# A causal attention kernel: the triangle of a diagonal unit moved from two matmuls to one product on VectorE

### What does this kernel compute?

```python
k = jnp.einsum('bkhl,ld->bkhd', k_lat, wk_up)
v = jnp.einsum('bkhl,ld->bkhd', v_lat, wv_up)
scores = jnp.einsum('bqhrd,bkhd->bhrqk', q, k) * scale
causal = jnp.tril(jnp.ones((Tq, Tq), dtype=bool))
scores = jnp.where(causal, scores, jnp.finfo(scores.dtype).min)
probs = jax.nn.softmax(scores, axis=-1)
y = jnp.einsum('bhrqk,bkhd->bqhrd', probs, v)
...
x = x + ga * attention(h)
h = layernorm(x) * (1 + cb) + sb
x = x + gb * (shared_expert(h) + routed_experts(h))
```

### What does the change do?

The constant `masked` holds ones and zeros in place of 0 and -30000. The two matmuls that added it are gone. VectorE gets a function `triangle(u)`: for a diagonal unit it waits for the exponential and multiplies the first 128 columns of both heads in `pT` by `masked`, in place. It runs at the list's item `("u", u+1)`, ahead of the pieces behind that item; the values of a diagonal unit wait for it instead of for the exponential. The weight load into the page of `masked` waits for the last triangle.

```diff
--- before.py
+++ after.py
@@ -339,7 +339,7 @@
     ob_np[64:96, 4, 4:8] = 1.0
     ob_np = ob_np.reshape(128, 40)
     d_ident32 = nc.inline_tensor(np.eye(128, dtype=np.float32), name="c_ident32")
-    d_mask = nc.inline_tensor(np.where(jj >= ii, 0.0, -30000.0).astype(np.float32).astype(bf), name="c_mask")
+    d_mask = nc.inline_tensor(np.where(jj >= ii, 1.0, 0.0).astype(np.float32).astype(bf), name="c_mask")
     d_ob = nc.inline_tensor(ob_np.astype(bf), name="c_ob")
     d_identb = nc.inline_tensor(np.eye(128, dtype=np.float32).astype(bf), name="c_identb")
     d_iota = nc.inline_tensor(jj.astype(np.float32).astype(bf), name="c_iota")
@@ -524,6 +524,7 @@
         v_st, v_hT, v_proj = sem("v_st"), sem("v_hT"), sem("v_proj")
         v_k2, v_knm, v_q2, v_kvb = sem("v_k2"), sem("v_knm"), sem("v_q2"), sem("v_kvb")
         v_z, v_x1, v_xr, v_h2 = sem("v_z"), sem("v_x1"), sem("v_xr"), sem("v_h2")
+        v_msk = sem("v_msk")
         v_mv, v_ln, v_lg = sem("v_mv"), sem("v_ln"), sem("v_lg")
         v_sub, v_top, v_hot, v_tab = sem("v_sub"), sem("v_top"), sem("v_hot"), sem("v_tab")
         v_slot, v_col = sem("v_slot"), sem("v_col")
@@ -733,8 +734,10 @@
                             gpsimd.wait_ge(p_proj, 6 * ((k - 16) // 2 + 1))
                     elif k == 0:
                         gpsimd.wait_ge(p_xt, 6)
-                    elif k in (1, 9):
+                    elif k == 1:
                         gpsimd.wait_ge(p_s, NU)
+                    elif k == 9:
+                        gpsimd.wait_ge(v_msk, 4 * 16)
                     elif k == 2:
                         gpsimd.wait_ge(d_y[k], 16 * Y_USES[k])
                     elif k == 3:
@@ -981,10 +984,6 @@
                         rows = slice(64 * hh, 64 * hh + 64)
                         t = pe.matmul(dst, k_aug[rows, 128 * j:128 * (j + 1)], q_aug[rows, c % 2, q0:q0 + w],
                                       start=True, stop=True)
-                    if j >= 4 * c:
-                        for hh in range(2):
-                            t = pe.matmul(sp[u % 2][:, hh, 0:128], identb[:], masked[:], start=False, stop=True,
-                                          skip_group_check=True)
                     t.then_inc(p_s, 1)
                     for hh in range(2):
                         freed[2 * (u % 2) + hh] = (a_exp, u + 1)
@@ -995,7 +994,10 @@
                     lo, w = unit_span(u)
                     zb = 4 + p % 2
                     o = lo - 512 * c
-                    pe.wait_ge(a_exp, u + 1)
+                    if j >= 4 * c:
+                        pe.wait_ge(v_msk, 16 * c + 4 * p + j - 4 * c + 1)
+                    else:
+                        pe.wait_ge(a_exp, u + 1)
                     if j == 0:
                         claim(zb)
                     for n in range(4):
@@ -1339,6 +1341,18 @@
                     vec.wait_ge(v_knm, 2 * c + 1)
                     vec.reduce_max(knm[:, 1, c:c + 1], knm[:, 0, 0:c + 1], axis=AX).then_inc(v_knm, 1)
 
+                def triangle(u):
+
+                    c, p, j = UNITS[u]
+                    if j < 4 * c:
+                        return
+                    vec.wait_ge(a_exp, u + 1)
+                    if u == 0:
+                        vec.wait_ge(d_const, 80)
+                    block = pT[:, u % 4, :, 0:128]
+                    vec.tensor_tensor(block, block, masked[:, None, :].to_broadcast([128, 2, 128]),
+                                      ALU.mult).then_inc(v_msk, 1)
+
                 def divide(c, p):
 
                     vec.wait_ge(a_rd, 4 * c + p + 1)
@@ -1563,6 +1577,10 @@
                         q_square(n)
                     elif kind == "kn":
                         k_norm(n)
+                    elif kind == "u" and n:
+                        triangle(n - 1)
+                    elif kind == "pv" and n == NU - 2:
+                        triangle(NU - 1)
                     elif kind == "nz":
                         divide(n, item[2])
                     elif kind == "out":
```

### What does the profiler show before the change?

One profiled execution on the slowest core, in us unless ns is written; L12 is line 12 of the kernel. 1 busy time (PEld: TensorE's weight loads), 2 busy tenths in 40 slices (PEclk: granted clock), 3 DMA queues, 4 the chain that ended last, 5 costly groups with the idle time before them and its releaser, 6 DMA issues.

```text
span 786.5 us, 14527 instructions; the slowest of 8 cores (772.9 to 786.5 us)
## 1 busy us (share of the span) xinstructions
PE 604.9 (77%) x4067; PEld 281.6 (36%) x4067; DVE 383.4 (49%) x588; ACT 324.2 (41%) x428; POOL 263.4 (33%) x248
## 2 busy tenths in 40 slices
PE   0428777788887788763894999699888899989891
PEld 0425323232232223220342445245344455445440
DVE  4556396854347589670582465333322333333231
ACT  0242444655777568662332333133223233333230
POOL 3001452250000113140010024235665676666554
PEclk9958686995899889795798999899999999999996
DMA  9999569999803878769559587989999888888876
GB/s 221 233 312 322 109 156 224 245 217 214 240 1 86 224 224 211 213 176 207 138 158 214 140 230 217 203 171 159 158 129 138 141 133 124 133 132 121 108 103 85
DMA packets 51176, 137.04 MB, mean 174 GB/s; under 512 B 6912, under 2 KB 7392, under 8 KB 51104
## 3 DMA queue, kind: packets, MB, share of 16 engines
q0 software_dynamic: 26752, 62.42, 52.0%
q1 hardware_dynamic: 23040, 73.41, 28.6%
q10 hardware_dynamic: 1312, 0.28, 0.2%
HBM read 128.47 MB, written 39.32 MB: 213 GB/s over the span
## 4 chain that ended last, share of the span: by engine, by line
DMA 39%; PE 25%; issue 14%; DVE 12%; ACT 5%; POOL 2%; SPq 1%; ACTq 1%; DVEq 1%; POOLq 0%
DMA y<-yb,idx_s 24%; PE sp L982 4%; PE sp L1085 3%; DMA xg<-h_rows 3%; PE ps L1003 3%; DMA wm<-wmod 3%; DMA h_rows<-h_rows 3%; PE ps L939 3%; DVE acc L1234 2%; DMA xg<-h_rows,idx_g 2%; PE ps L1085 2%; ACT pT L1676 2%; DMA identb<-c_identb 2%; DVE xw L1356 1%; DVE lnt L1374 1%
## 5 line engine op out<-in xcount | busy, mean ns | idle before, releaser
L1676 ACT ACTIVATE pT<-sp 128x1024 bf16<-128x1024 f32 (+3 forms) x160 | 138.8, 896 | 83.8 <-PE sp L986 42.7
L1089 PE MATMUL sp<-w_q,xT 128*128 x624 | 151.1, 386 | 5.2 <-issue 3.6
L808 POOL DMA_INDIRECT y<-yb,idx_s x78 | 122.7, 1573 | 87.2 <-DMA y<-yb,idx_s 62.3
L1709 ACT COPY xT<-ps 128x1024 bf16<-128x1024 bf16 x55 | 55.6, 1011 | 118.8 <-PE ps L1078 118.7
L1511 DVE TENSOR_TENSOR act_s<-sp,silu_s 128x512 bf16<-128x512 f32 x55 | 38.0, 691 | 133.4 <-PE sp L1089 109.5
L1530 DVE SCALAR_TENSOR_TENSOR yb<-ps,w_slot,gbv 128x512 f32<-128x512 f32 x78 | 58.5, 750 | 76.2 <-PE ps L1089 37.5
L1723 ACT ACTIVATE silu_s<-sp 128x512 bf16<-128x512 f32 x55 | 32.8, 597 | 144.1 <-PE sp L1089 108.1
L1089 PEld LDWEIGHTS sp<-w_q,xT 128*128 128x128 bf16 x624 | 60.2, 99 | 75.5 <-issue 23.5
L1089 PE MATMUL ps<-w_q,actT 128*128 x312 | 77.7, 394 | 1.1 <-ACT actT L1715 1.1
L697 POOL TENSOR_TENSOR st_mv<-st_mv,lane_c 128x1 f32<-128x1 f32 x16 | 8.9, 555 | 202.5 <-DVE st_mv L1364 202.5
L982 PE MATMUL sp<-q_aug,k_aug 64*128 64x512 bf16 (+3 forms) x320 | 65.4, 403 | 11.9 <-ACT pT L1676 10.4
(11 more groups left out here) (208 smaller groups left out, 807.7 us busy)
## 6 DMA issues: line engine op xcount, KB each, us to landing
wm<-wmod SPq DMA_DIRECT2D x48, 512.0 KB, 16.9
xr<-x SPq DMA_DIRECT2D x16, 512.0 KB, 19.8
w_q<-w_up POOLq DMA_DIRECT2D x16, 512.0 KB, 10.9
w_q<-w_down POOLq DMA_DIRECT2D x16, 512.0 KB, 13.0
w_q<-w_gate POOLq DMA_DIRECT2D x16, 512.0 KB, 10.9
xw<-x SPq DMA_DIRECT2D x16, 512.0 KB, 6.5
y<-xw SPq DMA_DIRECT2D x16, 512.0 KB, 5.7
yb<-y SPq DMA_DIRECT2D x9, 512.0 KB, 9.5
```

Of the source, the lines that this page charges most:

```text
L808: gpsimd.indirect_dma_start(dy_half[:, :], bass.IndirectOffsetOnAxis(ap=idx_s[:, dch, r:r + 1], axis=0), yb[:, t % 2, cols], None, compute ...
L1089: m = pe.matmul(dst, lhsT, w_q[k // 4][:, bass.ds(o, HE)], start=start, stop=stop)
L1676: act.activation(pT[:, u % 4, :, 0:w], sp[u % 2][:, :, 0:w], ACT.Exp).then_inc(a_exp, 1)
L1709: act.copy(xT[t % 2][:].rearrange("p a b -> p (a b)"), psb[4]).then_inc(a_xt, 1)
```

### How fast was the old version?

| | |
|---|---|
| time, median of 3 runs | 783.18 us (781.13 to 785.64) |
| profiled execution | 788.08 us; span of its slowest core 786.5 us |
| busy in the span: TensorE, VectorE, ScalarE, GpSimd | 604.9, 383.4, 324.2, 263.4 us |
| stretch of the attention units on that core | 93 to 360 us |
| 200 to 250 us: TensorE, VectorE, ScalarE busy; granted clock | 43.3, 25.3, 37.1 of 50 us; 0.93 |
| 250 to 300 us: the same | 38.0, 37.5, 31.5 of 50 us; 0.83 |
| chain that ended last: DMA, TensorE, issue, VectorE, ScalarE | 39%, 25%, 14%, 12%, 5% |

### What was expected?

Between 93 and 360 us TensorE's ordered stream, in places together with VectorE, was taken as the bound. Terms of -10, +1 and +5 us gave -4 us in attention, 3.5 us arriving: 779.7 us, range 770 to 791.

### Did it help?

The kernel now needs 1.3% more time.

The changed kernel took 793.72 us (median of 4 runs, 791.25 to 795.89) against 782.74 us of the kernel before on the same chip: ratio 1.0129, 95% interval 1.0100 to 1.0157. That is 10 us slower by the ratio, 11 us by the medians. Some executions of every one of these kernels fall into a state that is some per cent slower, and the times, ratios and intervals in this document are those of the others. The profiled execution took 793.77 us; its slowest core spans 792.2 us.

The account below looks back on a forecast made before the run.

Parts of the forecast that it names:

- the 20.1 us of the mask matmuls: Attention, TensorE: busy time of 128 removed matmuls ahead of diagonal units' exponentials; half counted as path, -10 us.
- TensorE's wait for VectorE as 12.8 us: From 300 to 350 us: TensorE waits 12.8 us for a VectorE already busy 80%; cited for the slower case.
- 0.22 us each, 14 us in all: Attention, VectorE: estimated busy time of the 64 added products of 256 columns.
- the hop to one more engine: Diagonal units: values wait for one more engine, mostly hidden behind later scores; about +1 us in all.
- three or four diagonal units stalled by 1 to 2 us: Mostly the last two chunks: triangles stand behind pieces such as the norm's passes in VectorE's order; +5 us.
- the load behind attention: Behind attention: a load of 21.4 us, issue to landing, may swallow some gain; 3.5 us arrive.
- The prediction's rival: Last two chunks: VectorE becomes the limit, its 14 us of products outweigh the matmuls; about 790 us; slower 0.31.

### Why the change made the kernel slower

The main cause is that the mask moved from TensorE's own queue to VectorE, an engine that TensorE's ordered stream already waited for. The kernel went from 782.7 to 793.7 us (by the ratio +1.29%, interval 1.00 to 1.57%), and experiments split that, each as a ratio to the kernel before on the same chip:

- The two mask matmuls removed and nothing put in their place: 0.9943, which is -4.5 us.
- The 64 products as well, into a scratch tile and behind no exponential: 0.9999, so VectorE's added busy time costs +0.56%, some 4.4 us (1.7 to 7 us with both intervals). By its middle value it alone eats the gain.
- The products tied to their exponentials, still into scratch: 1.0026; this +0.27% (2 us) lies within the intervals and is not shown.
- TensorE's values waiting for the product: 1.0129, another +1.03%, 8 us (5 to 11 us with both intervals). This is the largest term. With the values one unit later, the complete kernel fell to 1.0033, while the kernel before with the same lag stayed at 1.0006.

The trace points the same way. Only ahead of 12 of 64 products did VectorE idle for the exponential; the values waited 30.2 us in 26 places on the slowest core, where they had waited for no engine. Most of that is waiting moved and not added: against the kernel with the products in scratch, all of TensorE's waits for VectorE grew only from 57.1 to 59.6 us (medians of the cores). Where the norm's passes of 1.28 us each stood in front of a product, a unit of values waited 2.04 us.

Point by point, as the prediction had it (779.7 us, a range of 770 to 791, faster the likeliest):

*What the removal is worth.* The prediction halved the 20.1 us of the mask matmuls to 10 us of path. Measured were 4.5 us. This is the first step that failed, a term mis-sized by a factor of two. With the matmuls out, TensorE's waits for VectorE rose from 40.9 to 48.9 us (medians of the cores): it reached the next projection, the square of the queries and the norm's output sooner and waited there. The prediction gave TensorE's wait for VectorE as 12.8 us, which is one line of many. TensorE at 80% and VectorE at 66% busy (213 and 176 of 268 us on one core) did not mean that TensorE's time was the limit; the two hand work back and forth.

*What the product costs VectorE.* The prediction estimated 0.22 us each, 14 us in all, from 1.24 us for 2048 columns and a fixed part of 0.06 us (which make 0.21 us), and gave this busy time no place in the sum. The median product took 0.286 us, and the 64 together 18.4 to 19.3 us on the cores: between 2048 columns at 1.221 us and 256 at 0.286 us the slope is 0.52 ns a column and the fixed part 0.15 us. VectorE's busy time in attention rose by only 13.9 us (176.0 to 189.9), near the 14 by luck: neighbouring records overlap, and the squares of the queries took 2.6 us less in that trace (4.2 us instead of 6.8). And the busy time was not free: some 4.4 us reached the end though no matmul waited for a product. That it was left out of the sum is the second step that failed; these two terms turn the forecast gain into the loss. The Trainium skill, page "VectorE: DVE Perf Modes", section "The perf-mode tier table", gives 1224 ns for a bf16 `tensor_tensor` of 2048 elements. Its section "Side-by-side: where the cycles go for N=2048 bf16" counts some 150 cycles of init and decode, which at 0.96 GHz are an estimated 0.16 us. The trace agrees with both, with its 1.221 us and its 0.15 us.

*What the wait costs.* The prediction took +1 us for the hop to one more engine and +5 us for three or four diagonal units stalled by 1 to 2 us. The mechanism was right, a product late behind other pieces in VectorE's order. The price was near, 8 us (5 to 11) beside the 6 of the sum, but partly by luck, as number and place were off: 26 units waited, 1.2 us on average, and not mainly behind the second norm. On one core 17.7 of 29.5 us of these waits came before 249 us, where the first pass of that norm starts; the products stood there behind the statistics of the first norm, sums of the modulation of 1.28 us and more, and the square of the queries. The Trainium skill, page "Perfetto Trace Analysis", section "Optimizing Scalar/DVE Operations", speaks of Scalar and Vector engines that are not saturated but cause bubbles on others, and says that breaking up instructions may let work complete sooner. The trace shows such bubbles, 59.6 us of them beside a VectorE busy 68% of the stretch. No run here split an instruction.

*Where the wait's price shows.* Between the kernel with products in scratch and the changed one, the attention stretch grows by 8.5 us, but TensorE's waits for VectorE only from 57.1 to 59.6 us. The rest is matmul time: 203.2 against 197.1 us for the same matmuls, at a granted clock of 0.82 against 0.83 in the medians, and on one core 207.9 against 196.5 us at 0.82 against 0.85. One place shows it happen: behind waits of 0.60 and 1.62 us for products the granted clock stood at 0.50 from 250 to 253 us, where it was 1.00 before the change, and two scores took 0.61 us instead of 0.39. But this does not account for the loss. With the values one unit later the stretch became 6.5 us shorter at a clock of 0.81, no higher than the 0.82 of the change. And in the last chunk the clock was 0.83 already with the products in scratch, against 0.90 in the kernel before (medians of the cores). No run set the clock by itself, so how the 8 us divide between waiting and slower matmuls stays open.

*What follows attention.* The prediction let 3.5 of its 4 us gain arrive, as the load behind attention might swallow some. Nothing was swallowed of the loss: the attention stretch grew by 9 us (270.0 to 279.0, medians) and the kernel by 10 to 11.

*The other side.* The prediction's rival was that VectorE becomes the limit in the last two chunks and the time is then about 790 us; it gave slower 31%. That is closest to what came: on one core chunks 2 and 3 grew by 4.4 and 5.6 us, chunk 1 by 1.7, and chunk 0, all of it diagonal, shrank by 1. But VectorE's load is only about a third of what was lost (4.4 of 14.6 us, against 4.5 us gained); the wait of the values is more than half. So the theory that the wait alone made the loss fell as well: without it the kernel was no faster than before.

Moving the product up by one item halved TensorE's wait for it (29.4 to 16.0 us on one core) and gave no time that can be measured, 1.0115 against 1.0129: VectorE then idled for exponentials 22.5 us instead of 12.6, and in attention TensorE was busy 208.1 us instead of 203.2.

### What carries over to other kernels?

Before work is moved off the busiest engine, sum that engine's waits for the engine that is to take it: 41 us of waits in 270 us said that VectorE was on TensorE's path at 66% busy, and of 14.7 us of matmul time freed in attention 8 came back as more such waits. The waits of one line are not its price: 30 us of waiting for the product cost some 8 us, as most of it replaced other waits. In an in-order queue the place of a short instruction costs more than its length: 0.29 us of product made the values wait 1.2 us on average in 26 of 64 places. If it must move, give its reader more distance (one unit more of lag gave back 1 of 1.3%), rather than put the writer earlier.

### What did the runs show that was not expected?

- The same 1520 matmuls of the attention stretch took 196.5 us at a granted clock of 0.85 and 207.9 us at 0.82 on the same core number in two kernels. Scores of 512 columns took 0.61 us at a granted clock of 0.50 (1.2 GHz) behind a wait of 1.62 us, and 0.39 us at 1.00 (2.4 GHz) where there was none. Of these two levels, a share of 0.85 is more time at the upper one.
- 64 products, for which no matmul waited, cost some 4.4 us of the kernel's time (1.7 to 7 us), though VectorE was busy only two thirds of the stretch.
- The chunk with the most waiting for products, 9.6 us, became shorter; the last two, with 6.5 and 7.2 us, grew by 4.4 and 5.6 us on one core.
